# A fused attention kernel: the order of its start, the queues of its first stack loads, and the shape of its max turns

### What is the reference?

```python
x = x + 0.5 * moe(LN(x))
x = x + attn(LN(x))
x = x + 0.5 * moe(LN(x))

def moe(t):                       # N = 8192 tokens, E = 8 experts, top 2
    a_e = top_k(softmax(t @ gate_w.T), 2)
    keep = bincount(a_e, length=E) <= int(1.25 * N / E)    # an expert over it is dropped whole
    ...                           # silu MLP of kept experts, weighted

def attn(t):                      # 16 heads of 16
    q, k, v = t @ Wq.T + bq, t @ Wk.T + bk, t @ Wv.T + bv
    dots = where(causal, -1e9, (q * 16 ** -0.5) @ k.T)
    return softmax(dots) @ v @ Wo.T + bo
```

### What does the change do?

Loads: the first two x chunks are issued at once, the weights behind the first chunk's landing, split into those of q and k (`qk_weights_in`) and the others, and the other two x chunks behind all weights. Constants: GpSimd builds `row_of_head` first. VectorE copies it to `k_stack` for step 0 before the first layernorm, for step 1 behind the third part of the first projection, and for steps 2 and 3 behind the second projection; it clears two tiles instead of eight banks. First stack: its `q_stack` loads are issued by ScalarE's queue, its `k_stack` loads by SyncE's. Projection (1, 0) is made ahead of the loop, the five others in the loop at new places. `max_parts` becomes 128 columns wide for each tile, with 116 zero columns, and its turn fills all 128 partitions of the bank. The scratch that the compiler sets aside for DMA is given as 8192.

```diff
--- before.py
+++ after.py
@@ -79,8 +79,8 @@
     "top0": (2, 4),
     "count0": 2,
     "total0": 7,
-    "pro_qk": (4, 14, 26, 35, 44, 53),
-    "pro_before": (6, 16),
+    "pro_qk": (10, 20, 29, 38, 47),
+    "pro_before": (2, 13),
     "mtr": ((33, 40), (39, 44), (13, 39), (13, 44)),
 }
 NORM_STEP = 1
@@ -274,11 +274,11 @@
     def ones(*which):
         return [(3, "ones", i) for i in which]
 
-    plan = [(3, "warm", WARM[0])] + norm(0) + turn(0) + norm(1) + [(3, "weights",)] + ones(0) + project(0, 0) + turn(1)
-    plan += ones(*range(1, NG)) + project(0, 1)
-    plan += [(3, "use", "v", j) for j in range(4)] + [(3, "warm", WARM[1])]
-    jobs = {}
-    for i, u in enumerate(PLACE["pro_qk"]):
+    plan = [(3, "warm", WARM[0])] + ones(0) + norm(0) + turn(0) + norm(1) + [(3, "weights",)] + project(0, 0) + turn(1)
+    plan += ones(1) + project(0, 1) + ones(2, 3) + [(3, "use", "v", j) for j in range(2)] + [(3, "qload", 0)]
+    plan += [(3, "use", "v", j) for j in range(2, 4)] + [(3, "use", "qk", 1, 0), (3, "qload", 1), (3, "warm", WARM[1])]
+    jobs = {4: [(3, "q2", 1, 0)], 6: [(3, "q3", 1, 0)]}
+    for i, u in enumerate(PLACE["pro_qk"], 1):
         parts = [(3, "piece", (k,), "qk", 1 + i // 2, i % 2) for k in range(3)]
         for job, at in zip(parts + project(1 + i // 2, i % 2), (u - 3, u - 2, u - 1, u, u + 6, u + 8)):
             jobs.setdefault(at, []).append(job)
@@ -416,7 +416,7 @@
         max_diag = sb("max_diag", [P, 2, HG, TB])
         max_full = sb("max_full", [P, 2, HG, CT])
         max_rest = sb("max_rest", [P, HG, CT])
-        max_parts = sb("max_parts", [P, MPARTS, HG, TB], BF16)
+        max_parts = sb("max_parts", [P, TB, P], BF16)
         row_of_head = sb("row_of_head", [32, HG, 1], BF16)
         lg_t = sb("lg_t", [P, P])
         logits = [sb(f"logits{layer}", [P, NT, E]) for layer in range(2)]
@@ -463,6 +463,7 @@
         part_dram = nc.dram_tensor("part_dram", [NG, 2, 3, HG * HD, S], BF16, kind="Internal").ap()
 
 
+        qk_weights_in = sem("qk_weights_in")
         weights_in = sem("weights_in")
         gate_weight_in = sem("gate_weight_in")
         bias_scaled = sem("bias_scaled")
@@ -486,7 +487,7 @@
 
         wait_passed = {name: sem(f"wait_passed_{name}") for name in ("sync", "gpsimd")}
 
-        WEIGHT_DMAS = 6
+        WEIGHT_DMAS = 4
         CONSTS = 2
         STACK_IN = 16 * STACK_DMAS
         GATE_TURNS, CHUNK_TURNS, EXPERT_TURNS = 3, 5, 5
@@ -605,7 +606,11 @@
                 eng.dma_start(x_tiles(chunk * CT, CT), x[chunk * CT:(chunk + 1) * CT, :, :].rearrange("t p d -> p t d"))\
                    .then_inc(landed, 16)
 
-            for k in range(LOADS):
+            for k in range(2):
+                load_x(k, x_in[k])
+            eng.wait_ge(qk_weights_in, 32)
+            eng.wait_ge(weights_in, 16 * WEIGHT_DMAS)
+            for k in range(2, LOADS):
                 load_x(k, x_in[k])
 
             def moe_sync(layer):
@@ -635,10 +640,6 @@
                         eng.wait_ge(sig.parts_out[c], 32)
                         landed, cols = (sig.first_half_in, sig.stack_in[0])[c], slice(c * CW, (c + 1) * CW)
                         for r, times, part in RUNS:
-                            rows = slice(r * HD, (r + times) * HD)
-                            eng.dma_start(q_stack[rows, hq, :, cols],
-                                          part_dram[hq, 0, 0:times, :, cols].rearrange("k (d h) c -> (k d) h c", h=HG))\
-                               .then_inc(landed, 16)
                             for copy in range(times):
                                 rows = slice((r + copy) * HD, (r + copy + 1) * HD)
                                 eng.dma_start(k_stack[rows, hq, :, cols],
@@ -696,13 +697,19 @@
 
         @block.gpsimd
         def _(eng):
+            nc.gpsimd.memset(row_of_head[:, :, :], 0.0).then_inc(consts_step, 1)
+            eng.wait_ge(consts_step, 1)
+            for k in range(MPARTS):
+                nc.gpsimd.affine_select(out=row_of_head[:, :, :], in_=row_of_head[:, :, :],
+                                        compare_op=ALU.not_equal, fill=-1.0, base=-HG * k,
+                                        pattern=[[-1, HG], [0, 1]], channel_multiplier=1).then_inc(max_rows_ready, 1)
+                eng.wait_ge(max_rows_ready, k + 1)
             nc.gpsimd.memset(ident[:, :], 0.0)
             nc.gpsimd.memset(causal[:, :], 0.0)
             nc.gpsimd.memset(w_gate[:, :, E:32], 0.0)
             nc.gpsimd.memset(neg_half[:, :], -0.5)
-            nc.gpsimd.memset(row_of_head[:, :, :], 0.0)
             nc.gpsimd.memset(qk_scale[:, :], 1.0).then_inc(consts_step, 1)
-            eng.wait_ge(consts_step, 1)
+            eng.wait_ge(consts_step, 2)
             nc.gpsimd.affine_select(out=ident[:, :], in_=ident[:, :], compare_op=ALU.not_equal, fill=1.0,
                                     base=0, pattern=[[-1, P]], channel_multiplier=1)
             nc.gpsimd.affine_select(out=causal[:, CW - P:CW], in_=causal[:, CW - P:CW], compare_op=ALU.is_ge,
@@ -711,12 +718,7 @@
             for e in range(E):
                 nc.gpsimd.memset(rank[:, 0, e:e + 1], float(E - e))
             nc.gpsimd.memset(v_aug[:, :, :, HD:VW], 1.0).then_inc(consts_step, 1)
-            eng.wait_ge(consts_step, 2)
-            for k in range(MPARTS):
-                nc.gpsimd.affine_select(out=row_of_head[:, :, :], in_=row_of_head[:, :, :],
-                                        compare_op=ALU.not_equal, fill=-1.0, base=-HG * k,
-                                        pattern=[[-1, HG], [0, 1]], channel_multiplier=1).then_inc(max_rows_ready, 1)
-                eng.wait_ge(max_rows_ready, k + 1)
+            eng.wait_ge(consts_step, 3)
             nc.gpsimd.tensor_copy(ident16[:, :], ident[:, :]).then_inc(consts_ready, 1)
 
             def moe_pool(layer):
@@ -771,9 +773,11 @@
 
         @block.scalar
         def _(eng):
+            eng.wait_ge(x_in[0], 16)
             for dst, src in ((w_qk[:, :, :, :], wqk_t.rearrange("(c p) g f -> p c g f", p=P)),
-                             (qk_bias[:, :], bqk.rearrange("g p -> p g")),
-                             (w_v[:, :, :], wv_t.rearrange("(c p) f -> p c f", p=P)),
+                             (qk_bias[:, :], bqk.rearrange("g p -> p g"))):
+                eng.dma_start(dst, src).then_inc(qk_weights_in, 16)
+            for dst, src in ((w_v[:, :, :], wv_t.rearrange("(c p) f -> p c f", p=P)),
                              (v_bias[:, :], bv.rearrange("(c p) -> p c", p=P)),
                              (w_o[:, :, :], wo_t.rearrange("(c p) f -> p c f", p=P)),
                              (bo_row[:, :, :], bo.rearrange("(t d) -> t d", t=1).partition_broadcast(P))):
@@ -890,6 +894,15 @@
                     last.then_inc(sig.late_free, 1)
                 elif kind == "weights":
                     eng.wait_ge(bias_scaled, 1)
+                elif kind == "qload":
+                    c = a[0]
+                    eng.wait_ge(sig.parts_out[c], 32)
+                    landed, cols = (sig.first_half_in, sig.stack_in[0])[c], slice(c * CW, (c + 1) * CW)
+                    for r, times, part in RUNS:
+                        rows = slice(r * HD, (r + times) * HD)
+                        eng.dma_start(q_stack[rows, 0, :, cols],
+                                      part_dram[0, 0, 0:times, :, cols].rearrange("k (d h) c -> (k d) h c", h=HG))\
+                           .then_inc(landed, 16)
             def idle():
                 eng.drain().then_inc(engine_idle, 1)
 
@@ -898,8 +911,8 @@
 
         @block.vector
         def _(eng):
-            for bank in st_bank + s_bank + [o_bank, misc]:
-                nc.vector.memset(bank[:, :], 0.0)
+            nc.vector.memset(o_bank[:, :], 0.0)
+            nc.vector.memset(max_parts[:, :, :], 0.0)
             eng.drain().then_inc(consts_ready, 1)
 
             def top2_op(given, table, t0, t1, k):
@@ -1021,7 +1034,9 @@
 
                     c, k = a
                     step, tiles = (hg + 1) % 2, slice(a[0] * CT, (a[0] + 1) * CT)
-                    mx, part = max_diag[:, step, :, tiles], [max_parts[:, i, :, tiles] for i in range(MPARTS)]
+                    mx, part = max_diag[:, step, :, tiles], [
+                        max_parts[:, tiles, KROWS + HG * i:KROWS + HG * (i + 1)].rearrange("p t h -> p h t")
+                        for i in range(MPARTS)]
                     eng.drain()
                     if c == 1 and k == 0:
                         nc.vector.tensor_tensor(mx, mx, max_full[:, step, :, :], ALU.max)
@@ -1066,13 +1081,15 @@
                     vector_aggregate(eng).then_inc(sig.stats_ready, 1)
                 elif kind == "weights":
                     if sig.spec:
-                        eng.wait_ge(weights_in, 16 * WEIGHT_DMAS)
+                        eng.wait_ge(qk_weights_in, 32)
                         nc.vector.tensor_scalar(qk_bias[0:HG * HD, :], qk_bias[0:HG * HD, :], HD ** -0.5, None,
```

(16 more changed lines are left out.)

### What did one profiled run look like?

One profiled execution on the slowest core, in us unless ns is written; L12 is line 12 of the kernel. 1 busy time (PEld: TensorE's weight loads), 2 busy tenths in 40 slices (PEclk: granted clock), 3 DMA queues, 4 the chain that ended last, 5 costly groups with the idle time before them and its releaser, 6 DMA issues.

```text
span 1370.9 us, 25088 instructions
## 1 busy us (share of the span) xinstructions
PE 1271.4 (93%) x8693; PEld 602.5 (44%) x8693; DVE 1093.2 (80%) x3527; ACT 940.9 (69%) x1697; POOL 397.0 (29%) x508
## 2 busy tenths in 40 slices
PE   6889999999999999999999999999999999999884
PEld 4433344444454444554444444544444544444332
DVE  6888888778887888878887788878888788779644
ACT  2257777777767677767767777676877677776652
POOL 3223322333223322232323323233223323222111
PEclk9989999999999999999999999999999999999987
DMA  4580433533325434234435333254442243340001
GB/s 133 105 166 13 71 70 58 101 71 73 69 42 100 90 70 70 51 66 96 70 59 101 66 74 65 48 101 89 70 70 49 35 100 70 58 70 32 1 1 34
DMA packets 57833, 95.18 MB, mean 69 GB/s; under 512 B 8353, under 2 KB 51489, under 8 KB 51745
## 3 DMA queue, kind: packets, MB, share of 16 engines
q1 hardware_dynamic: 55664, 92.30, 35.8%
q10 hardware_dynamic: 2032, 1.19, 0.3%
HBM read 59.91 MB, written 33.55 MB: 68 GB/s over the span
## 4 chain that ended last, share of the span: by engine, by line
PE 60%; DVE 22%; ACT 6%; issue 4%; DVEq 3%; DMA 2%; POOL 1%; SPq 1%; ACTq 0%; POOLq 0%
PE o_bank L1322 15%; PE s L1303 14%; PE st L1288 12%; DVE s L1014 9%; PE misc L1205 6%; PE misc L1189 4%; PE misc L1197 4%; DVE max_full L1018 3%; ACT probs L863 3%; PE misc L546 3%; DVEq L1025 2%; DVE xn L522 2%; ACT q_stack L850 2%; DVE stats L513 1%; DVE o_tok L1111 1%
## 5 line engine op out<-in xcount | busy, mean ns | idle before, releaser
L863 ACT ACTIVATE probs<-st 128x512 f32<-128x512 f32 (+1 forms) x1216 | 632.9, 581 | 192.8 <-PE st L1288 121.9
L1014 DVE CUSTOM_DVE_ANT_0 s<-s,causal 128x128 f32<-128x128 f32 (+3 forms) x1024 | 493.1, 502 | 132.2 <-PE s L1303 127.3
L1303 PE MATMUL s<-k_stack,q_stack 96*128 96x512 bf16 (+3 forms) x1536 | 494.0, 332 | 35.4 <-DVE max_full L1018 13.3
L1288 PE MATMUL st<-q_stack,k_stack 108*128 108x512 bf16 (+3 forms) x1536 | 486.3, 330 | 11.8 <-ACT probs L863 11.3
L1018 DVE TENSOR_REDUCE max_full<-s 128x1 f32<-128x512 f32 x512 | 349.6, 683 | 46.2 <-PE s L1303 45.9
L1322 PE MATMUL o_bank<-probs,v_aug 128*17 128x512 f32 (+3 forms) x3072 | 325.8, 496 | 5.6 <-POOL probs L737 5.3
L1303 PEld LDWEIGHTS s<-k_stack,q_stack 96*128 96x128 bf16 x1536 | 149.7, 98 | 364.8 <-DVE max_diag L1014 162.1
L737 POOL TENSOR_SCALAR_AFFINE_SELECT probs<-probs 128x512 f32<-128x512 f32 x256 | 163.2, 638 | 468.4 <-ACT probs L863 468.0
L1288 PEld LDWEIGHTS st<-q_stack,k_stack 108*128 108x128 bf16 x1536 | 150.1, 98 | 103.7 <-ACT probs L863 38.6
L749 POOL TENSOR_TENSOR qk<-qk,parts 128x512 f32<-128x512 f32 x64 | 75.0, 1172 | 285.5 <-ACT parts L823 285.5
L1014 DVE DVE_READ_ACCUMULATOR2_ANT max_diag<- 128x1 f32 x1024 | 143.3, 140 | 0.0
(11 more groups left out here) (115 smaller groups left out, 881.4 us busy)
## 6 DMA issues: line engine op xcount, KB each, us to landing
part_dram<-parts SPq DMA_DIRECT2D x128, 192.0 KB, 2.8
k_stack<-part_dram SPq DMA_DIRECT2D x186, 128.0 KB, 7.0
q_stack<-part_dram SPq DMA_DIRECT2D x31, 384.0 KB, 5.1
x_all<-x SPq DMA_DIRECT2D x16, 512.0 KB, 11.4
q_stack<-part_dram SPq DMA_DIRECT2D x31, 256.0 KB, 7.4
out<-x_all SPq DMA_DIRECT2D x7, 1024.0 KB, 11.5
q_stack<-part_dram SPq DMA_DIRECT2D x33, 128.0 KB, 9.0
k_stack<-part_dram SPq DMA_DIRECT2D x12, 64.0 KB, 2.9
```

The costliest lines, as they stand in the source:

```text
L863: nc.scalar.activation(probs[:, g % 2, h - part:h + 1, 0:width], st_bank[i % 3][:, 0:share * width] .rearrange("p (h c) -> p h c", c=width ...
L1014: nc.vector.tensor_tensor_reduce(out=bank, in0=bank, in1=causal[:, CW - width:CW], scale=1.0, scalar=-BIG, op0=ALU.add, op1=ALU.max, accum ...
L1288: score = nc.tensor.matmul(st_bank[i % 3][:, part * width:(part + 1) * width], k_stack[0:KROWS + MROWS, hg, h, jb * P:(jb + 1) * P], q_sta ...
L1303: nc.tensor.matmul(s_bank[u % 3][:, 0:width], q_stack[0:KROWS, hm, h, ib * P:(ib + 1) * P], k_stack[0:KROWS, hm, h, j0:j0 + width], start= ...
```

### What were the times without the change?

| | |
|---|---|
| median of 3 runs | 1371.47 us (1370.71 to 1372.22) |
| profiled execution, its own time | 1372.64 us |
| span of its profile | 1370.9 us |
| granted clock, mean | 0.981 |
| PE, DVE, ACT, POOL busy | 1271.4 (93%), 1093.2 (80%), 940.9 (69%), 397.0 (29%) us |
| PE matmul `s` L1303 / `st` L1288 / `o_bank` L1322 | 494.0 / 486.3 / 325.8 us |
| DVE masked maximum L1014, x1024 | 493.1 us |

### What was expected?

TensorE and VectorE together bound the steady state, one chain of weights, projection, split, store and stack load the start; 5.5 (to the first `s` matmul) + 2 + 2.5 = 10 us off gave 1361.5 us, range 1357 to 1367.5.

### What happened to the run time?

New time over old: 0.9963, so close to no change.

| | before | after |
|---|---|---|
| median | 1371.62 us (1370.48 to 1372.22, 6 runs) | 1366.41 us (1365.99 to 1367.5, 6 runs) |
| ratio to before | | 0.9963, 95% interval 0.9953 to 0.9972 |
| span of the profile | 1370.9 us | 1364.3 us |
| PE busy | 1271.4 us | 1257.0 us |
| granted clock, mean | 0.981 | 0.983 |

A forecast was written before the change was run, and what follows sets the result against it.

The forecast's parts named there:

- The later batches only shift: Steady state of the eight batches: work unchanged, since a turn of 12 columns already takes 219 ns; no gain expected there.
- The first projection 1.0 us sooner: Start of the kernel: first projection waits only for its own weights, at about 13.2 us instead of 14.15, -1.0 us.
- The subtractions -2.6 us: Splitting the first projections into parts: moving VectorE's constant-row copies away speeds the first and third-part subtractions, -2.6 us.
- The second queue -1.9 us: First stack's loads: nine issued one after another every 0.6 us become six beside three, -1.9 us.
- The projection out of the loop -2 us: Loop from 34.67 to 38.5 us, limited by TensorE: one projection moves into the wait ahead of it, about -2 us.
- The second stack -2.5 us: Second stack, landed at 69.8 us with VectorE idle 2.67 us: projections four units earlier, landing near 60, about -2.5 us.
- The way to the other side: Slower case: moved copies and ScalarE's blocking load issues delay second half and second stack, turns dearer; 1375 us, chance 0.04.

### Why was the prediction right in its direction and wrong in its sum?

The kernel became faster by 5.2 us, inside the range that was given, but by half of the 10 us that the sum came to, and by another road. The main cause is the shape of the turns, the matmuls that transpose the row maxima, from which nothing had been expected. With the turns alone changed, the kernel took 1368.65 us instead of 1371.8 us, 3.1 of the 5.2 us, and with all of the change but the wide matmul 1371.45 us, no measurable gain. The new prologue adds 3.3 us by the trace up to ScalarE's first copy of `o_bank`, where the first batch is under way, instead of 10. That the time fell into the range of 1357 to 1367.5 us was luck: a gain that the prediction had put at nothing filled part of what the prologue failed to give, and without the wide matmul 1371.45 us would have been outside.

**"The later batches only shift" was wrong.** It was argued that a matmul of 12 columns already lasts 219 ns, so that the wide one can bring nothing. The duration is right (218 ns after); the cost stands beside it. At five of the eight groups of turns in a batch TensorE needed 0.2 us less from the matmul ahead of a group to the one behind it (0.60 against 0.40 us in one of them), at two 0.1 us less, and at one nothing. Of these 1.2 us about 0.5 come through as time: five batches took 799.4 us with narrow turns, whether the prologue was old or new, and 797.0 and 796.7 us with wide ones. The Trainium skill, TensorEngine Tiling (Array Packing), Key Properties, says "Changing tiling mode (not just tile) drains the TensorE"; by that rule 12 columns among matmuls of 128, if they count as another mode, would cost a stop on either side. The traces agree, with 0.26 us ahead of a narrow turn and 0.34 behind it, against 0.17 and 0.23 us. Whether a change of mode is what happens inside, no run here shows.

**The first projection 1.0 us sooner: it came 0.2 us later, 14.41 instead of 14.24 us.** The x chunk and the weights did arrive early enough. But VectorE's copy of constant rows, moved ahead of the layernorms, now ran beside GpSimd's build of the identity matrix: 2.15 us instead of 0.29, and the warm-up of TensorE started at 6.38 instead of 5.34 us. With this copy alone put back, the first projection started at 12.33 us and the kernel took 1364.2 us, which is 2.2 us less, though the intervals of the two overlap. The prediction had priced this very contention, 3.26 against 1.15 us for a subtraction, at the place that the copies left, and not at the place where one of them went. The Trainium skill, SBUF — State Buffer, in "SBUF: two separate sides", states that VectorE and GpSimd share a port pair under an exclusive lock that is held for the whole instruction. By that rule GpSimd's 0.29 us of work would end just behind the copy; the trace agrees, 5.15 against 5.00 us. It goes against the rule for four memsets of GpSimd that began beside the same copy and lasted about as long as before, 0.53 us for the longest.

**The subtractions -2.6 us, by moving VectorE's copies away from them: right.** Third part 1.16 us instead of 3.26, and from the first projection to its parts 6.47 us instead of 9.12.

**The second queue -1.9 us: the term was sized at issues saved and worth nothing.** With all loads in one queue again the kernel took 1365.8 us, against 1366.4. Counted from the first projection, the loads of the first half landed 1.1 us earlier by two queues, but TensorE was not there: the extra projection and the 20 warm-up matmuls behind it kept it busy until 32.7 us, while the loads had landed at 31.7 (28.34 and 3.4 us). The sum had TensorE waiting for the stack there, as before, although it moved 2 us of matmuls ahead of that point. That is the second half of the error: the first `s` matmul came at 32.73 and not 29.2 us.

**The projection out of the loop -2 us: about 1.5, and mostly for another reason.** The first `s` matmul of 512 columns started at 41.99 us before and 38.50 after, 7.3 and 5.8 us behind the first one of all. But the next projection had moved up into the place of the one that left: ahead of that point there were ten projection matmuls before and still eight after. What changed is the granted clock. Before, TensorE was idle for 3.68 us ahead of the first `s` matmul, its clock was 0.50 (1.2 GHz) from 34.67 to 36.50 us, and a pair of projection matmuls took 1.17 us; after, it had no such wait, its clock was 1.00 (2.4 GHz), and a pair took 0.60 us.

**The second stack -2.5 us: the landing moved as forecast, the gain turned into a wait.** It landed at about 61.7 us (the last load issued at 52.37, 9.3 us on the way), forecast near 60. But the other projections had moved up with it. `parts` holds one projection of each half of the tokens, so the first half of head group 3, (3, 0), can't be split before the store of (2, 0) has landed; that store stood behind the nine loads of the second stack and took 8.72 us. ScalarE, GpSimd and VectorE stood in line for it, VectorE for 6.75 us at unit 44. Before, it had waited 2.67 us for the second stack and 1.8 us for a projection between 50 and 75 us. With the last two projections alone six units later the wait was 1.9 us and the kernel took 1361.5 us, 4.9 less than the change; with the stores in another queue 1363.3 us. So the wait is what kept the gain back: at ScalarE's first copy of `o_bank` the lead was 3.3 us with the change and 8.4 us with the two projections later. That this last kernel came to the 1361.5 us of the forecast does not bear the sum out, since the wide turns' gain is in it.

**The way to the other side** named VectorE's copies, ScalarE blocked in its loads and a late second half, at 1375 us. The copies did slow the second half: its third subtraction took 3.25 us beside them, against 1.16 before. But its store was issued at 28.97 us, against 32.67, so it wasn't late. ScalarE was blocked, by a store and not by its loads, and it cost gain, not time over before. The wide turn that it called slightly dearer is the cheaper one.

What stays open: without the wide matmul the lead of 3.4 us that the new prologue has at the start of the first batch is 0.3 us at the end of the span, in the one trace of each kernel. It is 3.3 us at 300 us, 1.4 at 419, 1.3 at 1219 and 0.3 at the end. Of the first loss 1.6 us went where the granted clock fell to 0.50; at the end it was 0.79 from 1300 to 1340 us, against 0.83 before. Why the clock fell in these places and not in the others is not known, nor whether the other runs of this kernel, with 1371.45 us as their median, lost their lead in the same way. The wide turn is worth 3.1 us added alone and 5.0 us taken out of the whole change; 0.5 us for each of eight batches is 4 us, an estimate from the five batches above. The 95% interval of a ratio is 1.3 to 2.3 us on either side, so differences of 2 us between kernels are not firm.

### What carries over to other kernels?

Price a small matmul by the distance between its neighbours, not by its own duration: here a shape that differs from theirs cost more than 116 columns of zeros. When an instruction moves off one collision, look at what stands where it goes: the same copy that freed a subtraction of 2 us held back the warm-up by 1.8. And when work is moved up, the first thing to look at is the buffer it reuses and the transfer that frees it: here a store behind nine loads landed 9.4 us after its issue. From another queue it landed 3.6 us earlier, and with the work that needs it placed later the wait was filled.

### What did the runs show of the hardware?

- While the loads of a stack ran (DMA share 1.02 from 50 to 60 us), a store of 192 KB took 8.72 us from SyncE's queue and 7.44 us from ScalarE's; a store with no stack load under way took 2.76 us. The Trainium skill, DMA: Bandwidth & Descriptors, "Issuing engines are not separate DMA queues", states that DMAs of all issuing engines run on the same 16 DMA engines and that more issuers save only the time of issue; these two stores agree.
- A stop of 1.2 us of TensorE in the middle of the kernel was followed by a granted clock of 0.50 (1.2 GHz) from 338 to 340 us in one trace, and by 1.00 in another with a stop of the same length and the same cause. The trace with the lower clock was 1.6 us longer over that stretch.
- Where TensorE had waited 3.7 us for the first stack (the kernel before, and the one with the turns alone changed), the first `s` matmul took 0.29 us; where it had worked on without a stop, 0.22 to 0.23 us.
- VectorE's write of 16 elements into the wide tile took 0.21 us instead of 0.17, and its last subtraction 0.23 instead of 0.17: the wide layout is slightly dearer for VectorE. At the one group of turns in a batch where TensorE waits for that subtraction, its wait grew from 0.57 to 0.66 us.
